# Second attention of a four-layer network: values stacked on 128 rows, probabilities held twice

### What is the reference?

```python
q = (hidden_states @ Wq.T).reshape(bsz, q_len, H, HD).transpose(0, 2, 1, 3)
k = (cross_attention_states @ Wk.T).reshape(bsz, kv_len, KVH, HD).transpose(0, 2, 1, 3)
v = (cross_attention_states @ Wv.T).reshape(bsz, kv_len, KVH, HD).transpose(0, 2, 1, 3)
q = _rmsnorm(q, q_norm_w)
k = _rmsnorm(jnp.repeat(k, GROUPS, axis=1), k_norm_w)
scores = jnp.einsum('bhqd,bhkd->bhqk', q, k) * scale + attention_mask
probs = jax.nn.softmax(scores, axis=-1)
out = jnp.einsum('bhqk,bhkd->bqhd', probs, jnp.repeat(v, GROUPS, axis=1))
return out.reshape(bsz, q_len, H * HD) @ Wo.T
```

### What was edited?

In the second attention only (`a.rms`): `v1` holds for each tile and batch a block of 128 rows, the values' high half on the rows of the batch itself and the low half on the 64 others. The transposed probabilities are held for each batch on 128 rows as well: their high half twice, once on the rows where it was computed (two copies), once on the other 64 (two more copies, from the first); their low half on its own rows, with zeros, written once in the feed-forward before, on the others. `attend` then takes 4 matmuls on 128 rows in place of 6 on 64. The semaphore `pT_hi` counts the own halves and the doubles apart, and the low halves wait for the own ones. The next output weights' high halves are copied head by head: 0 and 1 on ScalarE ahead of the exponentials, 2 on VectorE, 3 on ScalarE after the queries' copy. `q_proj`'s squares write their unused output to `wide`; the first wait for key/value weights is split in two; some instructions of the steps 1 and 2 stand in another order.

```diff
@@ -357,7 +357,13 @@
     kvs = k_sb[:, HD:2 * HD]
 
     junk_k = prob[:, 3 * HD:4 * HD]
-    junk_q = [pT[:, h // 2, (2 + h % 2) * HD:(3 + h % 2) * HD] for h in range(HQ)]
+    junk_q = [wide[:, h * HD:(h + 1) * HD] for h in range(HQ)]
+
+    def rows_of(b):
+        return slice(b * S, (b + 1) * S)
+
+    def p_stack(b, hl):
+        return pT[:, hl, b * 256:(b + 1) * 256]
 
     junk_3 = v1[:, 0:2].rearrange("p a h c -> p (a h c)")
     hit_exp = mask
@@ -396,6 +402,12 @@
 
     def q_bank(st):
         return psY if st.t == 1 else psQ
+
+    def wo_ready(st):
+        return st.div(8) * 4 + 34
+
+    def pT_own(a, u):
+        return u.c + u.t + 1 if a.rms else u.c + 1
 
     def wkv_k(hl, k, width):
         return wkv[:, hl, k // 2, (k % 2) * width:(k % 2 + 1) * width]
@@ -641,7 +653,7 @@
                 else:
                     low_wkv(t.div(8) * 2 + 12)
             if t.res(8) == 2 and not (t.static and t.t >= 64):
-                low_wo(t.div(8) * 4 + 34)
+                low_wo(wo_ready(t))
         for n in range(5, NT):
             ln_rstd(3, n)
         def scale_wk(k):
@@ -849,13 +861,15 @@
                 need(pe, s["v_lo"], a.kv_n(st))
                 n = st.res(NT)
                 if n == 0:
-                    pe.wait_ge(ld["wkv_lo"], st.div(a.kv_period) * 2 + (a.wkv0 + 2))
+                    pe.wait_ge(ld["wkv_lo"], st.div(a.kv_period) * 2 + (a.wkv0 + (1 if a.rms else 2)))
                 if st.static and a.index == 0 and st.t < NT:
                     half = st.t // 4
                     pe.wait_ge(ld["ctx_lo"], half * 2 + 2)
                     pe.wait_ge(ld["ctx_lo_v"], half * 2 + 2)
                 for b in range(2 if a.index == 0 else 1):
                     for k in range(KT):
+                        if a.rms and n == 0 and k == 2:
+                            pe.wait_ge(ld["wkv_lo"], st.div(a.kv_period) * 2 + (a.wkv0 + 2))
                         for i, (xl, wl) in enumerate(PASSES):
                             lhsT = hidden(xl, k, n, b) if a.index == 0 else ctxT[:, xl, k, tok(n)]
                             m = mm(psKV[:, b * 256:(b + 1) * 256], lhsT, wkv_k(wl, k, 256),
@@ -893,6 +907,8 @@
 
             def attend(u):
                 pe.wait_ge(s["pT_lo"], u.c + 1)
+                if a.rms:
+                    pe.wait_ge(s["pT_hi"], pT_own(a, u) + 1)
                 need(pe, s["oT_lo"], u.c)
                 n = u.res(NT)
                 if a.index == 0:
@@ -901,11 +917,10 @@
                             m = mm(psO0[:, b * 256:(b + 1) * 256], a.v[:, n, vl, b * HD:(b + 1) * HD],
                                    pT[:, pl, b * 256:(b + 1) * 256], start=i == 0, stop=i == 2)
                 else:
-                    for i, (vl, pl) in enumerate(PASSES):
+                    for pl in (HI, LO):
                         for b in range(2):
-                            rows = slice(b * S, (b + 1) * S)
-                            m = mm(psO[:, b, 0:256], a.v[rows, u.res(a.ring), vl, 0:HD], pT[rows, pl, 0:256],
-                                   start=i == 0, stop=i == 2)
+                            m = mm(psO[:, b, 0:256], a.v[:, u.res(a.ring), b], p_stack(b, pl),
+                                   start=pl == HI, stop=pl == LO)
                 m.then_inc(s["pv"], 1)
 
             def out_proj(w, first, last):
@@ -1479,7 +1494,8 @@
                     need(act, s["ms"], rms_at(st.t - 2))
                     nc.scalar.activation(junk_k, psKV[:, 0:HD], ACT.Square,
                                          accum_out=ssq[:, st.res(2), 4:5]).then_inc(s["squares"], 1)
-                    copy(a.v[:, st.res(a.ring), HI], psKV[:, HD:2 * HD]).then_inc(s["v_hi"], 1)
+                    copy(a.v[rows_of(0), st.res(a.ring), 0], psKV[rows_of(0), HD:2 * HD])
+                    copy(a.v[rows_of(1), st.res(a.ring), 1], psKV[rows_of(1), HD:2 * HD]).then_inc(s["v_hi"], 1)
                     return
                 kv = psKV[:].rearrange("p (b c) -> p b c", b=2)
                 copy(k_sb[:].rearrange("p (b c) -> p b c", b=2), kv[:, :, 0:HD]).then_inc(s["k_read"], 1)
@@ -1495,22 +1511,40 @@
             def pT_hi(u):
                 act.wait_ge(s["p_tr"], u.c + 1)
                 need(act, s["pv"], u.c)
+                if a.rms:
+                    copy(p_stack(0, HI)[rows_of(0)], psP[rows_of(0), 0:256])
+                    copy(p_stack(1, HI)[rows_of(1)], psP[rows_of(1), 0:256]).then_inc(s["pT_hi"], 1)
+                    act.wait_ge(s["pT_hi"], pT_own(a, u))
+                    for b in range(2):
+                        d = copy(p_stack(b, HI)[rows_of(1 - b)], p_stack(b, HI)[rows_of(b)].bitcast(f32))
+                    d.then_inc(s["pT_hi"], 1)
+                    return
                 copy(pT[:, HI, 0:4 * keys], psP[:, 0:4 * keys]).then_inc(s["pT_hi"], 1)
+
+            def wo_heads(st, *heads):
+                for h in heads:
+                    act.wait_ge(s["wo_used"], st.div(8) * 32 + a.done * 4 - 3 + h)
+                    if h == 3:
+                        act.wait_ge(ld["wo_hi"], wo_ready(st) + 3)
+                    high("wo", wo[:, HI, h], stage_o[:, h], (st.div(8) + 10) * 16)
 
             for t in steps(act, STEPS, a.unroll, a.lead, a.done):
                 t1, t2 = t.back(1), t.back(2)
+                next_wo = a.rms and t.res(8) == 2 and t.t < STEPS
                 units = [] if a.rms else units_of(t)
                 scores_first = not a.rms and not units
                 if scores_first:
                     scores_lo(t1)
                 if not a.rms and not t.exists:
                     ln_hi(next_ln, 3)
+                if a.rms and t.t == 2:
+                    squares(t)
                 if t2.exists:
                     pT_hi(t2)
                 if not a.rms and t.t == STEPS - 1:
                     act.wait_ge(s["q_units"], STEPS)
                     high_wq(8)
-                if t.exists and a.rms:
+                if t.exists and a.rms and t.t != 2:
                     squares(t)
                 for k in units[:-1]:
                     unit_hi(k)
@@ -1549,6 +1583,8 @@
                 if a.rms and t.t == 2:
                     kT_hi(t)
                     qT_hi(t)
+                if next_wo:
+                    wo_heads(t, 0, 1)
                 if t1.exists:
                     exps(t1)
                 if t2.exists and t.exists and a.rms:
@@ -1563,9 +1599,9 @@
                         high_wkv(4, 504)
                     else:
                         high_wkv(t.div(16) + 1)
-                if t.res(8) == 2 and not (t.static and t.t >= STEPS) and (a.rms or t.t > 2):
-                    need(act, s["wo_used"], t.div(8) * 32 + a.done * 4)
-                    high_wo(t.div(8) + (9 if a.rms else 0))
+                if t.res(8) == 2 and 2 < t.t < STEPS and not a.rms:
+                    need(act, s["wo_used"], t.div(8) * 32)
+                    high_wo(t.div(8))
                 if t.exists and not (a.rms and t.t == 2):
                     if a.kv_new(t) and (a.rms or t.t != 1):
                         kT_hi(t)
@@ -1573,6 +1609,8 @@
                         qT_hi(t)
                         if t.t == 0:
                             ln_hi(2, NT - 1)
+                if next_wo:
+                    wo_heads(t, 3)
                 if t2.exists and t.exists and not a.rms:
                     oT_hi(t2)
                 if not a.rms and a.norm_slot(t) == "between":
@@ -1997,12 +2035,15 @@
             def mean_squares(st):
                 n, first = st.res(2), HQ if st.t == 2 else 0
                 need(dve, s["rms"], rms_at(st.t - 2))
-                if first:
-                    dve.wait_ge(s["squares"], st.t * 2 + 1)
-                    V.tensor_scalar(ms_eps[:, n, 0:first], ssq[:, n, 0:first], 1.0 / HD, RMS_EPS, ALU.mult,
-                                    ALU.add).then_inc(s["ms"], 1)
                 dve.wait_ge(s["squares"], st.t * 2 + 2)
                 V.tensor_scalar(ms_eps[:, n, first:5], ssq[:, n, first:5], 1.0 / HD, RMS_EPS, ALU.mult,
+                                ALU.add).then_inc(s["ms"], 1)
+
+            def q_mean_squares(st):
+                n = st.res(2)
+                need(dve, s["rms"], rms_at(st.t - 2))
+                dve.wait_ge(s["squares"], st.t * 2 + 1)
+                V.tensor_scalar(ms_eps[:, n, 0:HQ], ssq[:, n, 0:HQ], 1.0 / HD, RMS_EPS, ALU.mult,
                                 ALU.add).then_inc(s["ms"], 1)
 
             def q_normalise(st):
@@ -2039,7 +2080,9 @@
             def v_lo(st):
                 dve.wait_ge(s["v_hi"], a.kv_n(st) + 1)
                 if a.rms:
-                    sub_hi(a.v[:, st.res(a.ring), LO], psKV[:, HD:2 * HD], a.v[:, st.res(a.ring), HI]).then_inc(s["v_lo"], 1)
+                    sub_hi(a.v[rows_of(1), st.res(a.ring), 0], psKV[rows_of(0), HD:2 * HD], a.v[rows_of(0), st.res(a.ring), 0])
+                    sub_hi(a.v[rows_of(0), st.res(a.ring), 1], psKV[rows_of(1), HD:2 * HD],
```

(27 more changed lines are left out.)

### What does the profiler show before the change?

One profiled execution on the slowest core, in us unless ns is written; L12 is line 12 of the kernel. 1 busy time (PEld: TensorE's weight loads), 2 busy tenths in 40 slices (PEclk: granted clock), 3 DMA queues, 4 the chain that ended last, 5 costly groups with the idle time before them and its releaser, 6 DMA issues.

```text
span 1526.3 us, 27829 instructions
## 1 busy us (share of the span) xinstructions
PE 1486.2 (97%) x9660; PEld 1310.6 (86%) x9660; DVE 1004.8 (66%) x2443; ACT 818.2 (54%) x2854; POOL 380.2 (25%) x390
## 2 busy tenths in 40 slices
PE   8999999999999999999999999999999999988997
PEld 7999999999999998887888888888888888776785
DVE  7566556655665567876666666666666587889776
ACT  4455455645554546446565656565656563555652
POOL 5102010201020102233232323232323241633421
PEclk9999999999999999999999999999999999999999
DMA  5100100010010100110101010101010002111001
GB/s 213 37 29 29 43 29 29 29 43 29 29 36 21 43 29 27 56 42 29 42 29 42 29 42 29 43 29 43 29 42 29 32 8 66 39 36 58 27 15 59
DMA packets 14960, 60.48 MB, mean 40 GB/s; under 512 B 2100, under 2 KB 3636, under 8 KB 9832
## 3 DMA queue, kind: packets, MB, share of 16 engines
q1 hardware_dynamic: 14824, 58.72, 11.0%
HBM read 56.62 MB, written 2.10 MB: 38 GB/s over the span
## 4 chain that ended last, share of the span: by engine, by line
PE 56%; issue 28%; DVE 8%; POOL 4%; ACT 2%; DMA 1%; SPq 0%; POOLq 0%; ACTq 0%; DVEq 0%
PE psY L920 15%; PE psQ L839 11%; PE psKV L861 8%; PE psSO L808 3%; PE psSO L907 2%; PE psTP L871 2%; POOL wo L515 2%; PE psSO L809 2%; PE psQ L824 2%; PE psTP L891 1%; PE psTP L824 1%; PE psQ L764 1%; POOL wkv L515 1%; POOL wq L515 1%; PE psQ L1208 1%
## 5 line engine op out<-in xcount | busy, mean ns | idle before, releaser
L920 PE MATMUL psY<-wo,oT 128*128 128x512 f32 x1536 | 384.8, 399 | 0.9 <-POOL wo L515 0.2
L920 PEld LDWEIGHTS psY<-wo,oT 128*128 128x128 f32 x1536 | 278.2, 188 | 64.8 <-POOL wo L515 2.3
L515 POOL TENSOR_TENSOR wo<-stage_o,wo 128x512 fp32r<-128x512 f32 x68 | 87.3, 1315 | 310.7 <-ACT wo L1363 310.7
L1363 ACT ACTIVATE pT<-psTP 128x512 fp32r<-128x512 f32 (+1 forms) x128 | 62.8, 491 | 163.1 <-PE psTP L891 163.1
L1451 ACT ACTIVATE prob<-wide,neg_mx 128x128 f32<-128x128 f32 x256 | 99.7, 391 | 78.8 <-DVE neg_mx L1988 78.7
L630 POOL TENSOR_TENSOR rms<-ms_eps,minus_half 128x5 f32<-128x5 f32 (+1 forms) x64 | 74.1, 1157 | 259.7 <-DVE ms_eps L2005 259.0
L1448 ACT ACTIVATE prob<-s_sb,neg_mx 128x64 f32<-128x64 f32 x256 | 86.0, 337 | 92.4 <-DVE neg_mx L1988 92.4
L1845 DVE TENSOR_TENSOR pT<-psTP,pT 128x512 fp32r<-128x512 f32 (+1 forms) x128 | 71.1, 556 | 76.9 <-ACT pT L1363 76.1
L861 PEld LDWEIGHTS psKV<-wkv,arena 128*128 128x128 f32 x768 | 99.8, 190 | 8.4 <-DVE kT L2033 4.0
L861 PE MATMUL psKV<-wkv,arena 128*128 128x256 f32 x768 | 103.4, 284 | 0.9 <-DVE kT L2033 0.8
L839 PE MATMUL psQ<-wq,hT 128*128 128x512 f32 x384 | 103.9, 408 | 0.0
(11 more groups left out here) (321 smaller groups left out, 3416.6 us busy)
## 6 DMA issues: line engine op xcount, KB each, us to landing
stage_o<-in_wo SPq DMA_DIRECT2D x16, 1024.0 KB, 4.8
stage_q<-in_wq SPq DMA_DIRECT2D x15, 1024.0 KB, 5.4
stage_kv<-in_wkv SPq DMA_DIRECT2D x12, 512.0 KB, 3.5
stage_q<-in_ctx SPq DMA_DIRECT2D x16, 256.0 KB, 2.8
stage_o<-in_ctxT SPq DMA_DIRECT2D x2, 1024.0 KB, 5.5
stage_q<-in_base SPq DMA_DIRECT2D x2, 1024.0 KB, 5.1
out<-x_res SPq DMA_DIRECT2D x8, 256.0 KB, 2.3
stage_q<-in_wq SPq DMA_DIRECT2D x4, 256.0 KB, 5.4
```

Of the source, the lines that this page charges most:

```text
L515: g.tensor_tensor(dst[LO], stage, dst[HI].bitcast(f32), ALU.subtract).then_inc(ld[done or what + "_lo"], 1)
L920: m = mm(psY[:], oT[:, ol, h, :], wo[:, wl, h, :], start=h == 0 and i == 0, stop=h == HQ - 1 and i == 2)
L1363: copy = lambda o, i: nc.scalar.activation(o, i, ACT.Copy)
```

### What were the times without the change?

| what | value |
|---|---|
| median of 3 runs | 1528.65 us (1526.57 to 1530.85) |
| profiled execution | 1528.09 us, span 1526.3 us, granted clock 0.997 |
| PE busy | 1486.2 us (97%), 9660 matmuls |
| DVE busy | 1004.8 us (66%) |
| ACT busy | 818.2 us (54%) |
| POOL busy | 380.2 us (25%) |
| 800 to 900 us (second attention): PE, DVE, ACT, POOL | 100.00, 61.63, 57.83, 29.68 us |

### What was predicted before the run?

TensorE's time per step in the second attention was taken to set the end. 4.5 us from fewer matmuls plus 0.7 from spread weights' copies made 5.2 us saved, so 1523.4 us, range 1519.0 to 1529.0.

### Faster or slower?

Change in run time: -0.3%.

The changed kernel takes 1524.27 us (median of 17 runs, 1522.97 to 1526.67) against 1529.32 us of the kernel before on the same chips (17 runs, 1526.57 to 1533.31): ratio 0.997, 95% interval 0.9963 to 0.9976, so 5.05 us less.

The account below looks back on a forecast made before the run.

Parts of the forecast that it names:

- TensorE sets the end, the others are hidden: Second attention: TensorE is busy without a gap, while ScalarE, VectorE and GpSimd idle a third or more of every step.
- 0.07 us a step, 4.5 us in all: Attend on TensorE: four 128-row matmuls need 0.48 us against 0.55 for six on 64 rows, over 64 steps.
- the division 0.55 / 6 = 0.09 us for a 64-row matmul: Attend's first matmul to the output product's first takes 0.55 us, shared equally among six matmuls: 0.09 us each.
- The 0.12 us for a 128-row matmul: Spacing of twelve 256-column matmuls in the key and value projection, (1.60 - 0.28) / 11, taken for attend's four new ones.
- The doubles stay off the path: ScalarE's extra copies of the probabilities should be there near 905.0 us, before attend starts at 906.87.
- 0.7 us won on the weights' copies: Spreading the output weights' copies saves at most 0.17 us in each of eight groups, 1.4 us; 0.7 counted.
- The way to a slower kernel: Longer ScalarE and VectorE chain makes TensorE wait 0.2 us a step, 0.13 lost 64 times: 1537 us; slower given 0.10.

### Why was the prediction right in its sum, and where its terms were off?

**The main cause.** The kernel became 5.05 us faster (1529.32 to 1524.27) because TensorE no longer goes from 128 rows to 64 and back in every step of the second attention. That round trip cost 0.31 us a step; the matmuls themselves became dearer, from three side-by-side pairs (0.37 us) to four full ones (0.48 us). The net is 0.20 us a step, 9.30 to 9.10. With all other work kept and only these matmuls put back on 64 rows the step was 9.30 us again and the kernel took 1532.79 us, 0.25% above the kernel before instead of 0.3% below. The 0.31 us is an estimate from two slopes: doubling the six 64-row matmuls added 0.37 us a step, and two more 128-row matmuls added 0.24. The Trainium skill says in TensorEngine Tiling (Array Packing), section Key Properties, that changing the tiling mode drains TensorE. The trace agrees: at both edges of the 64-row group the first weight load started with its matmul, and with full rows it started 0.03 and 0.11 us ahead.

**TensorE sets the end, the others are hidden: right in steady steps only.** ScalarE is 96 us busier and steady steps still have no gap; with the matmuls alone put back, steps 4 to 58 took 503.33 us against 503.32 before. In the first and last steps, where TensorE has less to do, the added pieces lie on the path: its waits in the first ones grew from 2.1 to 5.0 us.

**0.07 us a step, 4.5 us in all: wrong in size, by a factor of three.** Measured were 0.20 us a step. The step that failed is the division 0.55 / 6 = 0.09 us for a 64-row matmul; one more of them costs 0.37 / 6 = 0.06. It took the distance between two groups as the sum of six equal matmuls, though the group began and ended with a switch. The 0.12 us for a 128-row matmul was right: measured 0.12. And the time to the next group's start, 0.55 us before and 0.56 after, misses the gain: 0.10 us of it lies ahead of attend's first matmul (0.18 us behind the last scores matmul before, 0.08 after) and 0.10 us behind the output product's first (2.86 us to the next group before, 2.76 after).

**The doubles stay off the path: nearly right.** In a steady step they were done near 904.5 us (905.0 was forecast), with attend at 906.30. Without the two copies and their wait the kernel took 1524.4 us, no less than with them; at an equal granted clock it was at most some 1 us faster, and one wait behind step 2 was 0.8 us shorter.

**0.7 us won on the weights' copies: wrong in sign against the kernel before.** The two steps around a copy take 0.40 us more than steady ones, 0.17 before, so some 0.23 us is lost each time, six times in the steady stretch. The copies on GpSimd wait for the probabilities now, but they start no later behind attend (4.86 us, 4.93 before). What comes behind them got longer, and the steps got shorter. Before:

```profile
771.92 5.05 POOL L515 TENSOR_TENSOR wo<-stage_o,wo 128x512 fp32r<-128x512 f32 x4 [3.75 <-ACT wo L1363]
776.23 0.76 DVE L2005 TENSOR_SCALAR ms_eps<-ssq 128x5 f32<-128x5 f32 x1 [1.10 <-ACT prob L1480]
776.91 0.27 DVE L1845 TENSOR_TENSOR v<-psKV,v 128x128 fp32r<-128x128 f32 x1
778.54 0.69 DVE L2013 TENSOR_TENSOR q_sb<-psQ,rms 128x512 f32<-128x512 f32 x1
```

and after:

```profile
773.80 5.05 POOL L527 TENSOR_TENSOR wo<-stage_o,wo 128x512 fp32r<-128x512 f32 x4 [3.58 <-DVE prob L2032]
778.10 0.77 DVE L2039 TENSOR_SCALAR ms_eps<-ssq 128x5 f32<-128x5 f32 x1 [1.56 <-ACT prob L1495]
778.90 0.59 DVE L1883 TENSOR_TENSOR v<-psKV,v 64x128 fp32r<-64x128 f32 x2
780.98 0.69 DVE L2054 TENSOR_TENSOR q_sb<-psQ,rms 128x512 f32<-128x512 f32 x1
781.73 0.66 PE L885 MATMUL psTP<-ident,q_sb 128*128 128x128 f32 x4 [0.20 <-DVE q_sb L2054]
```

From the end of GpSimd's copies to the queries' normalising it is 1.57 us before and 2.13 after, 0.32 of it by the values' low half in two pieces, and TensorE, 0.2 us faster a step, now waits for it. With the matmuls back on 64 rows and all else kept the excess was 0.22 us, so most of the 0.23 us is lost only because TensorE's step is shorter. Spreading the copies was needed all the same: with them in one run of four as before, the excess was 1.31 us and the kernel took 1530.4 us, so the gain was gone.

**A term that was missing.** The prediction put the first and last steps at nothing. The start, up to step 4, lost 3.1 us and the last steps 2.2 us, of which 1.56 us was the lower clock in one execution. With only the matmuls put back, the loss stayed (step 2 to 4 took 21.40 us with 3.4 us at the lower clock, 20.76 in the changed kernel, 18.27 before), so it belongs to the added work of ScalarE and VectorE and its order. In step 2 TensorE waited 1.0 us longer for the queries, of which about 0.8 went with the doubles. It waited 0.9 us longer for the probabilities, whose exponentials stand behind two weights' copies of 1.15 us; with these copies behind the exponentials as before that wait was gone, but in an execution with 3.4 us at the lower clock just ahead of it, which hides part of a wait. How the rest divides between the split pieces and the order was not tried alone.

That the forecast of 1523.4 us came within 1 us of 1524.27 was luck: two errors cancelled. The steady stretch gave 9.34 us where 5.2 were expected, and the edges took about half of it back.

**The way to a slower kernel** (TensorE waiting 0.2 us in every step, 1537 us) did not occur: steady steps show no wait.

### What carries over to other kernels?

Price a group of matmuls on part of the rows by its edges as well: measure from the last matmul ahead of it to the start of the next group but one, and count the switch apart from the matmuls. Here 64-row pairs stream cheaper than full rows, and only a group as short as three pairs loses to the switch. Work given to engines that are idle on average was free only where TensorE sets the pace; look at the first and last steps, and at steps with a burst of copies, each by itself.

### What did the runs show of the hardware?

- Two 64-row matmuls of 256 columns on different rows and banks cost 0.12 us together (9.67 against 9.30 us a step with three pairs more), as much as one 128-row matmul (9.35 against 9.105 with two more). Going to 64 rows and back cost 0.31 us, by estimate from these slopes; 0.10 us of it shows ahead of the 64-row group and 0.10 behind the next group's first matmul.
- A small VectorE operation was held while GpSimd copied. In the changed kernel, with the copies of the output weights from 773.80 to 778.85 us, two operations on 5 columns:

```profile
778.10 0.77 DVE L2039 TENSOR_SCALAR ms_eps<-ssq 128x5 f32<-128x5 f32 x1 [1.56 <-ACT prob L1495]
...
787.42 0.17 DVE L2039 TENSOR_SCALAR ms_eps<-ssq 128x5 f32<-128x5 f32 x1 [1.39 <-ACT prob L1495]
```

The operation that began during the copies ends at 778.87, after 0.77 us; with GpSimd idle it takes 0.17. In the kernel before the same operation took 0.76 us and ended at 776.99, the copies at 776.97.
- The granted clock fell to 1.2 GHz for some 3.4 us behind a stretch in which TensorE was busy 8.20 of 9 us, and 12 matmuls took 4.59 us instead of 3.03.
